# A two-layer transformer kernel: batch 0 of the second layer prepared inside the last batch of the first, routing ahead of batch 1's layout

## The chip, the cores and the metric

One core of a Trainium2 chip runs the whole program in one launch. The metric is the device time of one execution in microseconds; the median over the runs of a kernel is compared. Engines are named as in the profile: PE is TensorE (PEld its weight loads), DVE is VectorE, ACT is ScalarE, POOL is GpSimd, SP is SyncE, which here only issues transfers.

## What is computed

The input `x` has 4 batches of 512 tokens of width 128. Two layers follow each other, each with an attention and a feed-forward part that both read the same normalised input:

```
for layer in (0, 1):
    xn = layernorm(x)
    x  = x + attention(xn) + experts(xn)

attention 0: 16 heads, q = sigmoid(xn Wq), k = sigmoid(xn Wk), linear attention
             (k^T v, then q times that over q times the sum of k), Wfc, + xn, layernorm with gamma, beta
experts 0:   best one of 8 experts (silu(xs Wg) * (xs Wu)) Wd, xs = xn * sigmoid(best logit), plus one shared expert
attention 1: 16 query heads, 4 key heads of width 8, q and k divided by their length and rotated,
             causal softmax, Wo
experts 1:   best two of 8 experts, weighted by the softmax of their two logits
```

## The kernel before

All of `x` (2048 tokens as 16 chunks of 128) stays in SBUF. Every engine runs a queue written out by hand, one function for each engine; semaphores alone tie them together, and each engine takes its instructions strictly in the order of the code. So a wait at the head of a queue holds everything behind it.

**Layer 0** goes over the four batches `b`. For each, PE makes K·x for 8 pairs of heads (L957), denominators (L968), transposes (L972), `kvw` (L981), broadcasts the reciprocals of the denominators (L990) and multiplies q by `kvw` (L1000). DVE copies the results (L1384, L1385), makes the reciprocals (L1391 to L1403, semaphore `rd3_set`), scales q (L1406) and adds `xn` (L1418); `finish0` normalises and adds the result to `x`. Ahead of the last batch stands the first expert stage (`block_matmuls(pe, 0)`), 23 blocks of 128 sorted tokens. Within the last batch the idle places take the shared expert (`shared_unit` on PE and ACT, its products on POOL at L655 and L657, `shared_down` on PE at L917, `shared_add` on DVE at L504); POOL gathers the routed tokens' results into `xs`. `layer_norm1(b, m)` adds them to `x` and normalises `m` batches for layer 1 (semaphore `xn_done[1]`).

**Layer 1** is driven by two tables. PE and ACT go through 16 groups `gi` (4 batches of 4 key heads) of 5 score tiles `t`. At iteration (`gi`, `t`) PE issues the scores of the next tile (L1058, mask L1061), ACT its exponential (L801), and PE the steps of P·v that have become possible (L1076); `o_transposes(gi - 1)` (L1088) stands at `t` = 3, `divide(gi - 1)` on DVE (L1513, L1515) behind it, `ao_transposes` (L1094) and `wo_matmuls` (L1100) of the batch before at `g` = 1, `wo_add` (L1522) on DVE. `BEHIND` puts a **piece** behind such an iteration: `("x", b)` transposes normalised tokens (L1016), `("qkv", b, i)` projects half a batch (L1029) and DVE copies it out (`take_qkv`), `("tr", b, j)` transposes packed q (`j` < 4, L1038) or k (L1043) and ACT copies that out, `("logits",)` makes all routing logits (L1019), `("ranks",)` counts them (L830, L831). `FIRST` are the nine pieces of batch 0, ahead of group 0. `PACK` puts the four steps of packing a batch into DVE's queue: `pack_norm`, `pack_rotate`, `pack_q`, `pack_k` (L1447 to L1485); PE waits for the last two by the semaphore `packed`.

Routing: after `logits` DVE runs `choose(1)`, after `ranks` it runs `place(1)`, which ends with the slots of all tokens (L1296). POOL then scatters 32 times (L623) into DRAM, and after group 7 (`BLOCKS_AFTER`) PE runs the second expert stage, 39 blocks (L444 transposes, L457 gate and up, L474 down). Its weights are loaded by SP at L580 over those of layer 0, and POOL splits them into high and low parts (`split_experts`, L612, L614) and moves the down weights (L619). After the stage POOL gathers twice 16 times (L629), DVE adds the results in group 14.

```
            pe.wait_ge(o_out, gi + 1)
            if gi % G1 == 0 and gi >= G1:
                pe.wait_ge(wo_out, gi // G1)
            elif gi >= 1:
                pe.wait_ge(ao_set, gi)
```

These are the waits of `o_transposes(gi)`: the first group of a batch writes the bank that `wo_add` of the batch before has read.

## Time and profile before

| | us |
|---|---|
| median of 3 runs | 510.02 |
| lowest, highest | 506.49, 515.30 |
| the profiled execution | 507.06 |
| its span, first to last instruction | 504.9 |
| PE busy in the span | 431.5 |
| DVE busy | 308.2 |
| ACT busy | 230.1 |
| POOL busy | 142.4 |

The span is counted from the first instruction to the last; the execution's own time is 2.2 us longer. Times in the rows below are microseconds from the span's start. "Idle before" in brackets is how long the engine stood still ahead of an instruction, with what ended that. The granted clock is a share of TensorE's full 2.4 GHz, so 0.50 is its lower level of 1.2 GHz.

### The profile page before, as it was taken

Reading aid. Unit: us, or ns where it says so; the run is one execution under the profiler, and the core shown is the slowest. Engines: PE = TensorE matmul, PEld = TensorE weight load, DVE = VectorE, ACT = ScalarE, POOL = GpSimd, SP = SyncE. Lnnn points to the kernel's source line nnn. Section 1 sums busy time; section 2 is a strip of 40 time slices with the busy share of each in tenths; the row PEclk is TensorE's granted clock in tenths of the full one; section 3 lists DMA queues with packets and bytes.
Section 4 is the critical chain, followed back from the end, with each engine's and each line's share of the span. In section 5 each row is a group of like instructions: output and inputs, shape, how many; then the busy total and the mean of one; then the engine's idle time right before and its main releaser. Section 6 shows DMA issues by size and latency. Waiting matters only on the chain.

```text
span 504.9 us, 9470 instructions
## 1 busy us (share of the span) xinstructions
PE 431.5 (85%) x3189; PEld 310.4 (61%) x3193; DVE 308.2 (61%) x918; ACT 230.1 (46%) x385; POOL 142.4 (28%) x135
## 2 busy tenths in 40 slices
PE   0797989989997998986455599989889999899995
PEld 0776769669584766766433275555468887555553
DVE  5941484789733666788899874583857777210081
ACT  2352340430525553440043245765656666678873
POOL 1300000005713000688193000477600000377600
PEclk9998999999999999998965786989979999799999
DMA  8990000001100221001600000011123232111111
GB/s 255 363 370 1 1 0 1 2 0 32 54 22 26 80 78 38 22 28 32 256 0 1 1 1 1 28 48 54 42 58 87 84 85 71 43 54 53 48 47 39
DMA packets 37670, 31.62 MB, mean 63 GB/s; under 512 B 4224, under 2 KB 35328, under 8 KB 37376
## 3 DMA queue, kind: packets, MB, share of 16 engines
q1 hardware_dynamic: 31616, 22.20, 13.9%
q0 software_dynamic: 3072, 6.30, 4.2%
q10 hardware_dynamic: 2944, 2.59, 1.7%
q8 instruction: 27, 0.44, 0.4%
q14 instruction: 11, 0.09, 0.1%
HBM read 18.75 MB, written 12.32 MB: 62 GB/s over the span
## 4 chain that ended last, share of the span: by engine, by line
PE 62%; DVE 21%; POOL 6%; issue 5%; DMA 3%; ACT 2%; ACTq 0%; DVEq 0%; POOLq 0%
PE ps L824 8%; POOL sorted_x L623 6%; PE ps L457 6%; PE ps L474 6%; PE ps L1076 6%; PE ps L1058 5%; PE ps L451 4%; PE ps L957 3%; PE ps L1061 3%; PE ps L1000 3%; PE ps L466 3%; DMA arenaA<-in_wfc 3%; PE ps L444 2%; DVE arenaA L1406 2%; PE ps L968 2%
## 5 line engine op out<-in xcount | busy, mean ns | idle before, releaser
L801 ACT ACTIVATE arenaA<-ps 128x1024 f32<-128x1024 f32 x80 | 80.6, 1030 | 47.5 <-PE ps L1061 46.9
L629 POOL DMA_INDIRECT xs<-sorted_y,slot x32 | 31.7, 989 | 123.0 <-DMA sorted_y<-yb 114.3
L715 ACT ACTIVATE arenaA<-ps 128x1024 f32<-128x1024 f32 x32 | 32.8, 1026 | 69.7 <-PE ps L824 69.7
L1076 PE MATMUL ps<-arenaA,arenaC 128*32 128x256 f32 (+2 forms) x640 | 51.4, 419 | 0.0
L623 POOL DMA_INDIRECT sorted_x<-xn,slot x32 | 33.1, 1035 | 61.3 <-DVE slot L1296 51.9
L474 PEld LDWEIGHTS ps<-experts,aT 128*128 128x128 f32 x248 | 34.9, 191 | 20.3 <-issue 18.8
L522 DVE TENSOR_TENSOR act<-sg,ps 128x256 f32<-128x256 f32 x62 | 26.1, 421 | 34.1 <-ACT sg L394 33.1
L1058 PE MATMUL ps<-scores_in 24*128 24x512 f32 (+3 forms) x256 | 43.7, 401 | 3.0 <-ACT scores_in L706 1.5
L623 POOL DMA_INDIRECT sorted_x<-xs,slot x16 | 15.8, 986 | 105.5 <-DVE xs L1412 101.0
L474 PE MATMUL ps<-experts,aT 128*128 x248 | 39.3, 281 | 2.5 <-ACT aT L398 2.5
L824 PE MATMUL ps<-high,low 128*128 128x512 f32 x144 | 39.2, 410 | 0.0
L1058 PEld LDWEIGHTS ps<-scores_in 24*128 24x128 f32 x256 | 22.3, 202 | 24.6 <-issue 16.9
L394 ACT ACTIVATE sg<-ps 128x256 f32<-128x256 f32 x62 | 23.8, 384 | 23.0 <-PE ps L457 11.5
L398 ACT ACTIVATE aT<-ps 128x256 f32<-128x256 f32 x62 | 23.9, 385 | 21.3 <-PE ps L466 21.3
L957 PE MATMUL ps<-xn,arenaA 128*128 128x129 f32 x256 | 31.1, 284 | 1.7 <-DVE lg L1332 1.0
L1513 DVE RECIPROCAL rsum<-ps 128x16 f32<-128x16 f32 x16 | 4.1, 257 | 45.3 <-PE ps L1088 45.2
L957 PEld LDWEIGHTS ps<-xn,arenaA 128*128 128x128 f32 x256 | 30.5, 200 | 1.9 <-issue 1.9
L1061 PE MATMUL ps<-maskb,identb 128*128 128x128 bf16 x256 | 30.6, 237 | 0.0
L824 PEld LDWEIGHTS ps<-high,low 128*128 128x128 f32 x144 | 26.5, 189 | 5.6 <-ACT arenaB L746 0.2
L1000 PEld LDWEIGHTS ps<-arenaB,arenaA 128*128 128x128 f32 x256 | 29.1, 192 | 0.3
L1000 PE MATMUL ps<-arenaB,arenaA 128*128 128x128 f32 x256 | 29.2, 275 | 0.0
L524 DVE TENSOR_TENSOR act<-act,ps 128x256 f32<-128x256 f32 x62 | 26.1, 421 | 2.1
(195 smaller groups left out, 847.6 us busy)
## 6 DMA issues: line engine op xcount, KB each, us to landing
experts<-in_experts SPq DMA_DIRECT2D x2, 3072.0 KB, 14.6
xb<-sorted_x SPq DMA_DIRECT2D x62, 64.0 KB, 1.8
sorted_y<-yb SPq DMA_DIRECT2D x62, 64.0 KB, 1.6
sorted_x<-zero SPq DMA_DIRECT2D x1, 2496.0 KB, 23.9
sorted_x<-zero SPq DMA_DIRECT2D x1, 1472.0 KB, 17.0
x<-in_x SPq DMA_DIRECT2D x4, 256.0 KB, 6.2
out_x<-x SPq DMA_DIRECT2D x4, 256.0 KB, 2.3
const<-in_const ACTq DMA_DIRECT2D x1, 640.0 KB, 10.5
```

The lines of the kernel that those rows point to most:

```text
L457: out = nc.tensor.matmul(bank(2 + t % 2), x_part[:, t % 2, :].bitcast(F32R), w[:].bitcast(F32R)[:, bass.ds(at[t], GU)], start=first, stop= ...
L474: last = nc.tensor.matmul(bank(6 + t % 2)[:, 0:D], aT[:, t % 2, a * P:(a + 1) * P], experts[:, bass.ds(at[t] + (down0 + a * D), D)], start ...
L623: pool.indirect_dma_start(out=xs_dr[l][:, :], out_offset=bass.IndirectOffsetOnAxis(slot[l + k][:, c:c + 1], 0), in_=src(c), in_offset=None ...
L629: pool.indirect_dma_start(out=dst(c), out_offset=None, in_=y_dr[l][:, :], in_offset=bass.IndirectOffsetOnAxis(slot[l + k][:, c:c + 1], 0)) ...
L715: nc.scalar.activation(dst, pair_banks(n), fn).then_inc(unit_out, 1)
L801: nc.scalar.activation(pT[:, n % 4, :].rearrange("p (a n) -> p a n", a=2), pair_banks(n), ACT.Exp, scale=float(1.0 / np.sqrt(np.float32(HD ...
L824: out = nc.tensor.matmul(dst, lhs.bitcast(F32R), rhs.bitcast(F32R), start=first, stop=last)
L957: last = nc.tensor.matmul(dst, Ks[:, i, u * P:(u + 1) * P], xn[:, b * CPB + i, :], start=(i == 0), stop=(i == CPB - 1))
L1000: last = nc.tensor.matmul(bank(4)[:, i * D:(i + 1) * D], QT[:, b % 2, u, i * P:(i + 1) * P], kvw[:, u, :], start=(u == 0), stop=(u == PAIR ...
L1058: nc.tensor.matmul(banks[:, bk, col:col + w], kT[rows, b % 2, g // 2, kc * P:(kc + 1) * P], qT[rows, b % 2, 2 * (g // 2) + hh // 2, kc * P ...
L1061: last = nc.tensor.matmul(banks[:, bk, col:col + P], identb[:], maskb[:], start=False, stop=(hh, kc, bk, col) in TILES[t][-2:])
L1076: last = nc.tensor.matmul(bank(4 + gi % 2)[VW * hh:VW * hh + VW, q0:q1], v9[:, b * CPB + kc, g, :], pT[:, (gi * NT + t) % 4, c0:c0 + q1 - q0],
```

## The change

Five things move, and buffers are laid out anew so that they can.

1. In the last batch of layer 0, `shared_down(0)` goes ahead of K·x, `shared_add(0)` and `layer_norm1(0, 1)` ahead of the denominators on DVE. PE issues `("x", 0)` and both `("qkv", 0, i)` between the batch's own steps; DVE packs batch 0 right behind its scaling of q, in the buffer `experts`, which is free then.
2. The load of the second layer's experts waits until batch 0's last transposes (`tr`, 0, 5) and its v are out of that buffer. It brings the gate and up weights alone; a second transfer puts the down weights in place after the split, and POOL's copy of them goes.
3. `BEHIND`: `x`, `qkv` of batch 1, `logits` and `ranks` keep their sequence, but batch 1's six transposes come together at (3, 3), behind the ranks; batch 3's projections move behind the second expert stage, its transposes later.
4. `PACK`: batch 1 is packed from (2, 4), behind `place(1)`; batches 2 and 3 at (4, 4) to (5, 2) and (8, 4) to (9, 2).
5. ACT copies out the projections of batches 0 to 2 in place of DVE.

```diff
-        BEHIND = {
-            (0, 1): ("x", 1), (0, 2): ("qkv", 1, 0), (0, 3): ("qkv", 1, 1), (1, 2): ("x", 2), (1, 3): ("x", 3),
-            (1, 4): ("logits",), (2, 1): ("tr", 1, 0), (2, 2): ("tr", 1, 1), (2, 3): ("ranks",), (2, 4): ("tr", 1, 2),
...
+        BEHIND = {
+            (0, 2): [("x", 1)], (0, 3): [("qkv", 1, 0)], (0, 4): [("qkv", 1, 1)],
+            (1, 3): [("x", 2)], (1, 4): [("x", 3)], (2, 0): [("logits",)], (2, 4): [("ranks",)],
+            (3, 3): [("tr", 1, j) for j in range(6)], (4, 2): [("qkv", 2, 0)], (4, 4): [("qkv", 2, 1)],
...
+            (8, 1): [("qkv", 3, 0)], (8, 4): [("qkv", 3, 1)],
...
-        PACK = {(0, 4): (1, 0), (1, 0): (1, 1), (1, 1): (1, 2), (1, 2): (1, 3),
-                (4, 0): (2, 0), (4, 4): (2, 1), (5, 0): (2, 2), (5, 1): (2, 3),
-                (6, 2): (3, 0), (6, 4): (3, 1), (7, 0): (3, 2), (7, 4): (3, 3)}
+        PACK = {(2, 4): (1, 0), (3, 0): (1, 1), (3, 1): (1, 2), (3, 3): (1, 3),
+                (4, 4): (2, 0), (5, 0): (2, 1), (5, 1): (2, 2), (5, 2): (2, 3),
+                (8, 4): (3, 0), (9, 0): (3, 1), (9, 1): (3, 2), (9, 2): (3, 3)}
...
-            sp.dma_start(experts[:], experts1_d).then_inc(experts_in[1], 16)
+            sp.wait_ge(piece_ps, piece_no("tr", 0, 5))
+            sp.wait_ge(v_set, 1)
+            sp.dma_start(experts[:, 0:E * GU], experts1_d[:, 0:E * GU]).then_inc(experts_in[1], 16)
+            sp.wait_ge(experts_low, 4)
+            sp.dma_start(experts[:, 0:E * GU].rearrange("p (e n) -> p e n", e=E)[:, :, 0:2 * D],
+                         experts1_d[:, E * GU:].rearrange("p (e d) -> p e d", e=E)).then_inc(experts_set, 16)
...
+            pool.wait_ge(piece_ps, piece_no("qkv", 3, 1))
             gather(1, 1, lambda c: yg2[:, c, :])
...
+                if piece[0] == "qkv" and piece[1] in QKV_BY_ACT:
+                    take_qkv(piece[1], piece[2])
...
                 last.then_inc(kvw_ps, 1)
-                units(3, 5)
+                if not more:
+                    pe.wait_ge(layer1_in, 48)
+                    fill_piece(("x", 0))
+                units(3, 4)
+                if not more:
+                    fill_piece(("qkv", 0, 0))
+                    pe.wait_ge(den_out, B)
+                    fill_piece(("qkv", 0, 1))
+                units(4, 5)
                 pe.wait_ge(rd3_set, b + 1)
...
+                if b == B - 1:
+                    shared_add(v, 0)
                 v.wait_ge(xk_ps, b + 1)
...
                 sync()
+                if b == B - 1:
+                    layer_norm1(0, 1)
                 v.wait_ge(den_ps, b + 1)
...
                 if b == B - 1:
-                    shared_add(v, 0)
-                    layer_norm1(0, 1)
+                    for step in pack_steps:
+                        step(0)
...
+                    for piece in BEHIND.get((gi, t), ()):
+                        take_piece(piece)
+                    if (gi, t) == (2, 4):
+                        place(1)
                     if (gi, t) in PACK:
                         q, step = PACK[gi, t]
                         pack_steps[step](q)
-                    if (gi, t) == (2, 4):
-                        place(1)
```

The rows that follow are instructions in the order of the built programs; each program has its own line numbers.

On DVE in the last batch of layer 0, before: the copy of K·x (L1385), the denominators up to `rd` (L1391 to L1403), the scaling of q (L1406), then `shared_add(0)` and the start of `layer_norm1(0, 1)`.

```order
L1385 COPY arenaB<-ps 128x256
L1391 TENSOR_SCALAR arenaC<-ps 128x512
L1392 RECIPROCAL arenaC<-arenaC 128x512
L1395 CAST mid<-arenaC 128x512
L1396 SCALAR_TENSOR_TENSOR arenaC<-mid,const,arenaC 128x512
L1398 CAST mid<-arenaC 128x512
L1399 SCALAR_TENSOR_TENSOR arenaC<-mid,const,arenaC 128x512
L1403 CAST rd<-arenaC 128x512
L1406 TENSOR_TENSOR arenaA<-arenaA,ps 128x512 x8
L504 TENSOR_TENSOR x<-x,ps 128x512
L1340 TENSOR_TENSOR x<-x,xs 128x512
```

Now, from the last instructions of `layer_norm1(0, 1)` (L1258) on, with the first of `pack_norm(0)` (L1450) at the end:

```order
L1244 SCALAR_TENSOR_TENSOR ny<-nt,ny 128x4
L1258 TENSOR_SCALAR xn<-x,mv,ny 128x128 x4
L1523 TENSOR_SCALAR arenaC<-ps 128x512
L1525 RECIPROCAL arenaC<-arenaC 128x512
L1528 CAST mid<-arenaC 128x512
L1529 SCALAR_TENSOR_TENSOR arenaC<-mid,const,arenaC 128x512
L1531 CAST mid<-arenaC 128x512
L1532 SCALAR_TENSOR_TENSOR arenaC<-mid,const,arenaC 128x512
L1536 CAST rd<-arenaC 128x512
L1539 TENSOR_TENSOR arenaA<-arenaA,ps 128x512 x8
L1450 TENSOR_TENSOR experts<-experts 128x640
```

The normalisation stood behind the scaling of q and now stands ahead of the denominators; the packing of batch 0 follows the scaling at once.

On DVE at iteration (2, 4), before: the end of `place(1)` (L1294 to L1296), then `divide(2)` (L1513, L1515) and the copies of a projection of batch 2 (L1432 to L1437).

```order
L1294 TENSOR_TENSOR ra<-oh,pos 128x128
L1295 TENSOR_REDUCE first<-ra 128x16
L1296 CAST slot<-first 128x16
L1513 RECIPROCAL rsum<-ps 128x16
L1515 TENSOR_TENSOR arenaB<-ps,rsum 128x4x32
L1432 COPY arenaB<-ps 128x256
L1433 COPY arenaB<-ps 128x64
L1437 COPY arenaC<-ps 128x4x8 x2
```

Now the end of `place(1)` (L1353 to L1355) is followed by `pack_norm(1)`, of which these are the first five instructions:

```order
L1353 TENSOR_TENSOR ra<-oh,pos 128x128
L1354 TENSOR_REDUCE first<-ra 128x16
L1355 CAST slot<-first 128x16
L1450 TENSOR_TENSOR arenaB<-arenaB 128x640
L1451 TENSOR_REDUCE nv<-arenaB 128x80
L1239 TENSOR_SCALAR nt<-nv 128x80
L1240 TENSOR_SCALAR ny<-nt 128x80
L1242 SCALAR_TENSOR_TENSOR nt<-ny,nv 128x80
```

The 26 instructions that pack batch 1's q and k now come between `place(1)` and batch 2's work, with `divide(2)` among them.

On PE at iterations (3, 2) to (3, 4), before: scores (L1058) and masks (L1061), P·v (L1076), `o_transposes(2)` (L1088) and two of the six transposes of batch 1's k (L1043), one behind (3, 2) and one behind (3, 3).

```order
L1076 MATMUL ps<-arenaA,arenaC 32x256 x4
L1043 MATMUL ps<-const,arenaB 128x128 x4
L1076 MATMUL ps<-arenaA,arenaC 32x256 x4
L1058 MATMUL ps<-scores_in 128x256 x4
L1061 MATMUL ps<-maskb,identb 128x128 x4
L1088 MATMUL ps<-const,arenaC 128x128 x4
L1043 MATMUL ps<-const,arenaB 128x128 x4
L1058 MATMUL ps<-scores_in 128x512 x2
```

Now, with the same steps at other lines (`o_transposes(2)` L1148, transposes of q L1003, of k L1008):

```order
L1136 MATMUL ps<-arenaA,arenaC 32x256 x8
L1118 MATMUL ps<-scores_in 128x256 x4
L1121 MATMUL ps<-maskb,identb 128x128 x4
L1148 MATMUL ps<-const,arenaC 128x128 x4
L1003 MATMUL ps<-const,arenaB 128x128 x16
L1008 MATMUL ps<-const,arenaB 128x128 x8
L1118 MATMUL ps<-scores_in 128x512 x2
```

All six transposes, four of q and two of k, stand in one place, ahead of the first score tile of batch 1.

## Rows read from the trace of the kernel before

**Rows 1.** Busy time by stretch; columns: us, busy of each engine, granted clock, DMA share, GB/s.

```profile
284.00:312.00 28.00, 27.47 (x204) 16.93 (x205) 16.31 (x50) 12.63 (x16) 0.00 (x0) 0.68 0.01 1
...
321.00:364.00 43.00, 40.32 (x385) 22.47 (x382) 27.06 (x76) 26.95 (x35) 33.12 (x32) 0.92 0.15 49
```

**Rows 2.** TensorE in order of time, last batch of layer 0; start, us, idle before.

```profile
198.73 7.38 PE L957 MATMUL ps<-xn,arenaA 128*128 128x129 f32 x64 [0.69 <-DVE yb L530]
...
223.13 1.95 PE L917 MATMUL ps<-shdn,arenaA 128*128 128x128 f32 x16
...
224.92 7.31 PE L1000 MATMUL ps<-arenaB,arenaA 128*128 128x128 f32 x64
...
236.40 0.63 PE L1016 MATMUL ps<-const,xn 128*128 128x128 f32 x4 [4.17 <-DVE xn L1199]
...
256.89 3.80 PE L1038 MATMUL ps<-const,arenaB 128*128 128x128 f32 x16 [11.29 <-DVE arenaB L1475]
...
263.38 0.50 PE L1058 MATMUL ps<-scores_in 24*128 24x512 f32 x2 [0.83 <-ACT scores_in L706]
```

**Rows 3.** TensorE in order of time, from routing to the second expert stage.

```profile
291.95 0.66 PE L1016 MATMUL ps<-const,xn 128*128 128x128 f32 x4
...
312.18 0.22 PE L831 MATMUL ps<-ohb,onesb 128*128 128x128 bf16 x1
...
322.18 0.50 PE L1058 MATMUL ps<-scores_in 24*128 24x512 f32 x2 [0.72 <-ACT scores_in L706]
...
335.07 0.66 PE L1094 MATMUL ps<-const,arenaB 128*128 128x128 f32 x4 [1.55 <-DVE arenaB L1515]
...
367.10 0.99 PE L444 MATMUL ps<-const,xb 128*128 128x128 f32 x2 [3.44 <-DMA xb<-sorted_x]
...
368.35 0.79 PE L457 MATMUL ps<-high,xbT 128*128 x1 [0.25 <-DVE xbT_low L515]
```

**Rows 4.** VectorE in order of time, from the denominators to the last normalisation.

```profile
211.02 0.69 DVE L1391 TENSOR_SCALAR arenaC<-ps 128x512 f32<-128x512 f32 x1 [2.12 <-PE ps L968]
...
217.63 0.43 DVE L1403 CAST rd<-arenaC 128x512 bf16<-128x512 f32 x1
...
225.84 0.69 DVE L1340 TENSOR_TENSOR x<-x,xs 128x512 f32<-128x512 f32 x1
...
272.32 1.11 DVE L1199 TENSOR_SCALAR zt<-zt,mv,ny 128x128 f32<-128x128 f32 x4
...
281.68 2.14 DVE L1199 TENSOR_SCALAR xn<-x,mv,ny 128x128 f32<-128x128 f32 x8
```

**Rows 5.** VectorE in order of time, packing of batch 1.

```profile
286.90 0.82 DVE L1450 TENSOR_TENSOR arenaB<-arenaB 128x640 f32<-128x640 f32 x1
...
296.88 0.69 DVE L1475 TENSOR_TENSOR arenaB<-arenaB 128x512 fp32r<-128x512 f32 x1
...
298.13 0.36 DVE L1484 CAST arenaB<-arenaB 128x384 fp32r<-128x384 f32 x1
```

**Rows 6.** GpSimd in order of time, split of the second layer's experts.

```profile
251.78 1.68 POOL L612 CAST high<-experts 128x1024 fp32r<-128x1024 f32 x1 [10.15 <-DMA experts<-in_experts]
...
265.10 2.34 POOL L614 TENSOR_TENSOR low<-experts,high 128x1024 fp32r<-128x1024 f32 x1
```

**Rows 7.** VectorE in order of time, beside that split.

```profile
265.47 2.00 DVE L1208 TENSOR_SCALAR nv<-mv 128x8 f32<-128x8 f32 x1
...
267.50 0.17 DVE L1180 TENSOR_SCALAR nt<-nv 128x8 int32<-128x8 int32 x1
```

**Rows 8.** VectorE in order of time, last instruction of the second layer's placement.

```profile
320.31 0.17 DVE L1296 CAST slot<-first 128x16 int32<-128x16 f32 x1
```

**Rows 9.** TensorE alone by stretches of 6 us; columns as in rows 1.

```profile
336.00:342.00 6.00, 6.00 (x42) 0.50 0.19 57
```

**Rows 10.** TensorE in order of time, around attention group 9.

```profile
445.12 0.42 PE L1076 MATMUL ps<-arenaA,arenaC 128*32 128x128 f32 x8
...
452.13 0.61 PE L1088 MATMUL ps<-const,arenaC 128*128 128x128 f32 x4
```

More of the change, by code:

```diff
@@ L779, in _ @@
                 nc.scalar.activation(kvw.rearrange("p (a u) d -> p a (u d)", a=2), ps[:, 4:6, :], ACT.Copy).then_inc(kvw_out, 1)
-                units(3, 8)
+                if more:
+                    units(3, 8)
+                else:
+                    take_piece(("x", 0))
+                    units(3, 4)
+                    take_piece(("qkv", 0, 0))
+                    take_piece(("qkv", 0, 1))
+                    units(4, 8)
+            sc.wait_ge(pool_set, 5)
+            nc.scalar.activation(v9[:, 0:CPB, :, 0:HD], first_v, ACT.Copy).then_inc(v_set, 1)
+            for j in range(6):
+                take_piece(("tr", 0, j))
             sc.wait_ge(y_ps, B)
-            for piece in FIRST:
-                if piece == ("tr", 0, 0):
-                    sc.wait_ge(shy_ps, B)
-                take_piece(piece)
             for gi in range(GROUPS):
@@ L805, in _ @@
                     before = divmod(n - 1, NT)
-                    if before in BEHIND and t > 0:
-                        take_piece(BEHIND[before])
-                if (gi, NT - 1) in BEHIND:
-                    take_piece(BEHIND[gi, NT - 1])
+                    if t > 0:
+                        for piece in BEHIND.get(before, ()):
+                            take_piece(piece)
+                for piece in BEHIND.get((gi, NT - 1), ()):
+                    take_piece(piece)
                 if gi == G1 - 1:
@@ L1362, in finish0, with take_qkv @@
                 link(V.tensor_tensor(xb4, xb4, zt[:], ALU.add))
+            def take_qkv(b, i):
+                src = bank(piece_bank(piece_no("qkv", b, i)))[:, 0:2 * 192].rearrange("p (c n) -> p c n", c=2)
+                qk = qk_of(b)
+                tick(V.tensor_copy(qk[:, i * 256:(i + 1) * 256].rearrange("p (c n) -> p c n", c=2), src[:, :, 0:128]))
+                tick(V.tensor_copy(qk[:, 512 + i * 64:512 + (i + 1) * 64].rearrange("p (c n) -> p c n", c=2),
+                                   src[:, :, 128:160]))
+                c0 = b * CPB + 2 * i
+                for k in range(2):
+                    last = V.tensor_copy(v9[:, c0 + k, :, 0:HD], src[:, k, 160:192].rearrange("p (g d) -> p g d", g=G1))
+                    if k == 0:
+                        tick(last)
+                last.then_inc(piece_out, 1)
@@ L1487, in take_piece @@
             def take_piece(piece):
-                if piece[0] in ("x", "tr"):
+                if piece[0] in ("x", "tr") or piece[0] == "qkv" and piece[1] in QKV_BY_ACT:
                     return
@@ L1540, in add_experts @@
                     sync()
-            v.wait_ge(sh_act, 2 * B)
-            for piece in FIRST:
-                take_piece(piece)
-            shared_add(v, 1)
-            for step in pack_steps:
-                step(0)
-            shared_add(v, 2)
-            shared_add(v, 3)
+            for b in range(1, B):
+                shared_add(v, b)
             layer_norm1(1, 1, CPB)
```

366 lines of the change are left out of this document (195 added, 171 removed), and 4 rows, old and new, of the table BEHIND.

## Prediction

> **What bounds the kernel now.** I read the busy time by stretch first, then TensorE's instructions in order of time, then VectorE's. TensorE is the busiest engine, and in the two stretches after its restart it hardly rests: 27.5 of 28 us between 284 and 312, 40.3 of 43 us between 321 and 364, though in the first of them at a granted clock of 0.68 [rows 1]. In front of them it starves. After the last batch of layer 0 it waits 4.2 us for the first normalised batch and 11.3 us for the packed q of batch 0 [rows 2], both VectorE's work, and the first score tile comes at 263.38. From there three moments matter: the transposes of `x(2)` at 291.95, the count of ranks at 312.18, and the first gate/up matmul of the second expert stage at 368.35 [rows 3]. Between the last two stands a chain: `place`, 32 scatters on GpSimd, the first load. TensorE fills that time with attention groups and is not far from being the bound itself. So the change has to be judged in three pieces: when the ranks come, what lies between ranks and expert stage, and what lies behind it.
>
> **First piece: when the ranks come.** `shared_down(0)`, 1.95 us [rows 2], is moved ahead of the K·x matmuls, which ended at 198.73 + 7.38 = 206.1; they now end at 207.9. VectorE copied their result until 2.12 us before 211.02, that is 208.9 [rows 4]: 2.8 us after them, now 210.7. Here `layer_norm1(0, 1)` is put in. It took 10.4 us before, from 225.84 [rows 4] to the transposes that wait for it at 236.40 [rows 2], with four GpSimd multiplications beside it. The same neighbours are there again, a little more of it is free; I take 8.3 us, between 10.4 and 5.6 (an estimate for no neighbours: half of the 11.5 us that `finish0(3)` and the normalisation of eight chunks take below): 219.0. TensorE's `x(0)` and both `qkv` pieces fit behind that without cost, as VectorE goes on with the denominators: 211.02 to 218.06, 7.0 us [rows 4], plus 2 for GpSimd, so `rd3` at 228.0, 10 us later than before. From `rd3` to the last matmul group took 224.92 - 218.06 = 6.9 us, less 0.9 of `shared_down(0)`: VectorE is free at 234.0, and packs batch 0. Alone a pack takes 298.49 - 286.90 = 11.6 us [rows 5]; with 1.6 for GpSimd it ends at 247.2. TensorE meanwhile runs that group (7.31 us, plus 1.7 as it comes out of a wait) to 243.2 and three `shared_down`, 5.8 us, to 249.0. Batch 0's transposes up to the first score tile took 263.38 - 256.89 = 6.5 us [rows 2]: the first score tile stands at 255.5, 8 us earlier, and the 11.3 us wait is gone.
>
> VectorE then adds `y` (2 us), the three shared terms (the last waits until 249.0; done 251.2), normalises batch 1 (5.6 us, 256.8), runs `finish0(3)` and `layer_norm1(2, 2)`. These two took 283.82 - 272.32 = 11.5 us [rows 4] with GpSimd idle: 268.3. But the change also moves the load of the experts behind `tr(0, 5)`, at about 254. Two thirds of the bytes remain. The whole load took 10.2 us to GpSimd's first cast, and the eight GpSimd operations from there 267.44 - 251.78 = 15.7 us [rows 6]. With 8 us for the load (bounds 6.8, two thirds, and 10.2), the split of the experts now runs from 262 to 278, on top of `layer_norm1(2, 2)`. What that does is seen beside the split before: a tiny operation of 0.17 us took 2.00 [rows 7] while one GpSimd operation of 2.34 us was running [rows 6], and about two such operations pass for each of GpSimd's. `layer_norm1` has 12 in a chain, then eight larger ones. Thus the normalisation ends at about 280, not at 268. The Trainium skill (SBUF — State Buffer, Who interferes with whom) says that VectorE's copies, tensor-scalar operations and two-input operations share a port pair with GpSimd and that the second to issue fully blocks until the first is done, while operations of one input outside the two-port modes don't contend; by it the end is at 280, and by the free rows alone 268. I take 280. TensorE reaches `x(2)` at about 255.5 + 17 = 272 (estimate: a group is 7.0 us [rows 10], 1.75 groups, the start of the pipeline and three pieces), so it waits some 8 us there. From `x(2)` to the ranks took 20.2 us [rows 3]; two transposes of q (2.2 us) now come later and part of it runs faster, 16 us. Ranks at 296, 16 us earlier. Bounds: 25 earlier without the collision (272 + 15), 12 with a slow clock.
>
> **Second piece: ranks to expert stage.** Before, 368.35 - 312.18 = 56.2 us. `place` still takes until 320.48 [rows 8], 8.3 us behind the ranks, and the scatters start as before. But batch 1 is now packed behind `place`, and only then are its six transposes possible, all of them at iteration (3, 3). From the first instruction of a pack to its q is 297.57 - 286.90 = 10.7 us [rows 5]: q is there at ranks + 19.0. TensorE gets to (3, 3) at ranks + 6 to 8, so it waits 11 to 13 us. Six transposes with their copies, 4 to 6.5 us, and group 4's first score tile comes at ranks + 25; before it was 322.18, ranks + 10 [rows 3]: +15. From that tile to the wait of 3.44 us that ends at 367.10 [rows 3] were 363.66 - 322.18 = 41.5 us. Out of it go two `qkv` pieces (1.7 us), the stall of 1.55 us at 335.07 [rows 3] and 3 us that the half clock behind that stall cost (6 us of work at a granted 0.50 [rows 9]). Into it comes a new stall: batch 2 is packed from (4, 4) to (5, 2) without a pause, and `wo_add(0)` stands behind the first three steps in VectorE's queue; `o_transposes(4)` at (5, 3) waits for it. VectorE needs 1.0 + 10.7 + 0.7 = 12.4 us from (4, 4), TensorE 6.5 (7.0 less a transpose, rows 10): 5.9 us, and 2.3 at half clock. That gives 43.4, and the first gate/up comes 2.2 us behind it (0.9 us of waits and 368.35 - 367.10): ranks + 70.6, against 56.2: +14.5 (12 to 17). The scatters, done at ranks + 56, no longer decide.
>
> **Third piece: behind the expert stage.** Two `qkv` pieces more (1.7 us), and batch 3 is packed at (8, 4) to (9, 2) ahead of `wo_add(1)`, which `o_transposes(8)` at (9, 3) waits for: the same 5.9 us and 2.3. TensorE has no slack here. +9.9 (7 to 12). The gathers into `yg2` now wait for `qkv(3, 1)`, but follow 16 others; nothing. GpSimd's copy of the down weights is replaced by a transfer with more than 60 us to spare; nothing.
>
> Sum: -16 + 14.5 + 9.9 = +8.4 us on the profiled execution's 507.06 (span 504.9, 2.2 around it): 515.5. That execution is 0.6% under the median of the runs shown, 510.02.
>
> **The rivals.** (a) No collision of experts and `layer_norm1(2, 2)`: the load lands late or VectorE is early. For it: they are only some 2 us apart. Against it: the chain would have to be 6 us ahead. -25 + 24.4: 506.5. (b) The new waits are hidden, as TensorE's sequence has slack in the scatter's shadow, and the early routing is kept whole: expert stage at ranks + 58, and nothing but the two pieces behind it: -16 + 2 + 1.7, 495. Against it: 40.3 busy of 43 us [rows 1]. It would also be what remains if the rows on VectorE's queue mislead me. (c) Slower: the clock. After a stall of only 1.55 us at 335.07 the granted clock was 0.50 for 336 to 342 [rows 9]; the change makes three stalls of 6 to 13 us in the stretches that are the bound. If after each some 11 us of TensorE work run at half clock, each costs 5.5 us instead of 1 to 2.5: +8.5 more, 524. It decides from about 9 us of half clock per stall. The Trainium skill (TensorE: Matmul & The Clock Gate, HAM oscillation) says that a kernel which lets TensorE starve again and again pays the warm-up each time; by it the time is 524, by the trace's short half-clock stretches 515.5.
>
> **How the numbers follow.** Forecast 0.40, (a) 0.22, (b) 0.10, (c) 0.28. About 2% is what a measurement tells from no change here: 507.06 ± 10. Faster: (b) but for 0.01, and 0.03 of (a): 0.12. Slower: 0.23 of (c) and 0.10 of the forecast: 0.33. Same: 0.55. The range goes from 498, between (b) and (a), to 525, just over (c); the forecast's own, from its bounds, is 507 to 522.
>
> **What would show it.** Right: the wait of 11.3 us before batch 0's transposes is gone and the first score tile stands near 255; `place` is followed by the pack; a wait of 11 to 13 us before the transposes of batch 1, of about 6 us before `o_transposes(4)` and `o_transposes(8)`; GpSimd's casts of the experts beside `layer_norm1(2, 2)`, with operations of 1 to 2 us; gate/up about 70 us behind the ranks. Wrong: gate/up within 60 us of the ranks, or no wait at (5, 3) and (9, 3), or a normalisation that ends before 270.

## The result and the profile after

The changed kernel takes 523.64 us (median of 4 runs, 522.41 to 525.11); the kernel before, in runs beside it, 510.54. The ratio is 1.0285, with a 95% interval of 1.0216 to 1.0354: slower. The profiled execution takes 523.79 us, its span is 522.0, 17.1 us over the span before. (Here and below a median is over all runs, a ratio over undisturbed ones alone, so the two can differ by about a per cent; the trace of experiment 7 is of a disturbed run.)

Cut at the two moments of [rows 3], the ranks and the first gate/up matmul of the second expert stage, the spans compare like this (us):

| piece | before | forecast | after |
|---|---|---|---|
| ranks | 312.18 | -16 | 300.56: -11.6 |
| ranks to first gate/up | 56.2 | 70.6 (+14.5) | 373.97 - 300.56 = 73.4 (+17.2) |
| from there to the end | 136.55 | +9.9 | 522.0 - 373.97 = 148.0 (+11.5) |
| sum | 504.9 | +8.4 | +17.1 |

TensorE in order of time, after the change (start, duration, instruction; in brackets the wait ahead of it and what ended it):

```profile
252.81 0.50 PE L1118 MATMUL ps<-scores_in 24*128 24x512 f32 x2 [0.69 <-ACT scores_in L733]
...
277.37 1.09 PE L981 MATMUL ps<-const,xn 128*128 128x128 f32 x4 [6.59 <-DVE xn L1258]
...
300.56 0.31 PE L883 MATMUL ps<-ohb,onesb 128*128 128x128 bf16 x1
...
319.49 3.50 PE L1003 MATMUL ps<-const,arenaB 128*128 128x128 f32 x16 [9.93 <-DVE arenaB L1477]
...
325.01 0.50 PE L1118 MATMUL ps<-scores_in 24*128 24x512 f32 x2 [0.69 <-ACT scores_in L733]
...
347.16 1.08 PE L1148 MATMUL ps<-const,arenaC 128*128 128x128 f32 x4 [5.55 <-DVE x L1595]
...
373.97 0.49 PE L478 MATMUL ps<-high,xbT 128*128 x1 [0.67 <-DVE xbT_low L538]
...
463.78 1.09 PE L1148 MATMUL ps<-const,arenaC 128*128 128x128 f32 x4 [5.80 <-DVE x L1595]
```

These answer to [rows 2, 3, 10]. The 11.3 us wait for the packed q is gone, and the first score tile stands at 252.81 instead of 263.38. Four waits stand in the rest: 6.59 us ahead of `x(2)`, 9.93 ahead of batch 1's transposes at (3, 3), 5.55 ahead of `o_transposes(4)` and 5.80 ahead of `o_transposes(8)`. All four are ended by VectorE, whose queue shows why (the rows answer to [rows 4, 5, 7, 8]):

```profile
269.01 2.22 DVE L1242 SCALAR_TENSOR_TENSOR nt<-ny,nv 128x8 f32<-128x8 f32 x1
...
275.08 2.14 DVE L1258 TENSOR_SCALAR xn<-x,mv,ny 128x128 f32<-128x128 f32 x8
...
291.60 0.29 DVE L1568 COPY lg<-ps 128x128 f32<-128x128 f32 x1 [13.89 <-PE ps L984]
...
308.53 0.83 DVE L1450 TENSOR_TENSOR arenaB<-arenaB 128x640 f32<-128x640 f32 x1
...
318.65 0.69 DVE L1477 TENSOR_TENSOR arenaB<-arenaB 128x512 fp32r<-128x512 f32 x1
...
345.72 0.69 DVE L1477 TENSOR_TENSOR arenaB<-arenaB 128x512 fp32r<-128x512 f32 x1
346.33 0.68 DVE L1595 TENSOR_TENSOR x<-x,ps 128x512 f32<-128x512 f32 x1
```

`layer_norm1(2, 2)` ends at 277.2, since its tiny operations take up to 2.22 us. Then VectorE has nothing to do for 13.89 us, until the logits; only behind `place` does it pack batch 1 (308.53), and TensorE waits for that q (318.65). At 346.33 `wo_add(0)` follows straight behind the q of batch 2.

GpSimd beside that normalisation (it answers to [rows 6]): the operation of 2.38 us ends at 271.21, and VectorE's of 2.22 us at 271.23.

```profile
260.85 1.04 POOL L640 CAST high<-experts 128x1024 fp32r<-128x1024 f32 x1 [16.24 <-DMA experts<-in_experts]
...
268.83 2.38 POOL L642 TENSOR_TENSOR low<-experts,high 128x1024 fp32r<-128x1024 f32 x1
```

The waits alone don't make the 17.1 us. TensorE by one long stretch, from 196 us to the end; the columns are the stretch's length, the busy time with the number of records, the granted clock, and the DMA engines' share and GB/s. First the kernel before, then the changed one:

```profile
196.00:504.90 308.90, 263.40 (x2133) 0.89 0.16 49
```

```profile
196.00:522.00 326.00, 275.05 (x2133) 0.85 0.16 46
```

The same 2133 records take 275.05 us of busy time instead of 263.40: 11.65 us more for the same work, at a lower granted clock. Idle time rose from 45.5 (308.90 - 263.40) to 50.95 (326.00 - 275.05), by 5.45 only: the change took waits out around the start of the second layer and put about as many into what follows. So two thirds of the loss is TensorE's clock: 76.0 us of its work from 196 us on ran at the lower of its two levels, 0.50 (1.2 GHz), against 51.6 us in the kernel before. Stretches at that level behind the four waits, in their order (columns as above):

```profile
277.40:300.60 23.20, 23.20 (x130) 0.50 0.09 32
...
319.40:322.60 3.20, 3.11 (x14) 0.50 0.15 49
...
347.00:360.00 13.00, 12.84 (x78) 0.50 0.15 45
...
463.80:469.40 5.60, 5.60 (x36) 0.50 0.19 47
```

The first goes on to 308.9 and holds 31.5 us of work in all, behind a wait of 6.59 us; the longest wait, 9.93 us, has the shortest stretch behind it. How long the half clock lasts does not follow from how long the wait was.

### The profile page after: what moved, and what is told of

It is laid out like the page before. It is cut to its first block, busy times and chain, and to the rows that moved or that the text cites. A ratio compares the mean times of both kernels' runs of the same rounds, so it can differ in the third digit from the quotient of the medians.

```text
span 522.0 us, 9473 instructions
## 1 busy us (share of the span) xinstructions
PE 443.6 (85%) x3189; PEld 315.0 (60%) x3193; DVE 305.2 (58%) x894; ACT 234.1 (45%) x404; POOL 141.2 (27%) x134
## 4 chain that ended last, share of the span: by engine, by line
PE 63%; DVE 28%; ACT 3%; issue 3%; DMA 2%; ACTq 0%; DVEq 0%
PE ps L1136 8%; PE ps L876 7%; PE ps L495 6%; PE ps L1118 6%; PE ps L478 5%; PE ps L472 4%; PE ps L1121 4%; PE ps L1048 3%; PE ps L1101 3%; PE ps L487 3%; DVE nt L1242 2%; DMA arenaA<-in_wfc 2%; DVE arenaA L1539 2%; PE ps L1148 2%; PE ps L1003 2%
## 5 line engine op out<-in xcount | busy, mean ns | idle before, releaser
L1136 PE MATMUL ps<-arenaA,arenaC 128*32 128x256 f32 (+2 forms) x640 | 56.7, 454 | 0.0
L1118 PE MATMUL ps<-scores_in 24*128 24x512 f32 (+3 forms) x256 | 46.9, 427 | 4.2 <-ACT arenaA L852 1.8
L1118 PEld LDWEIGHTS ps<-scores_in 24*128 24x128 f32 x256 | 23.9, 217 | 27.3 <-issue 16.3
L1121 PE MATMUL ps<-maskb,identb 128*128 128x128 bf16 x256 | 31.9, 245 | 0.0
L1101 PE MATMUL ps<-arenaB,arenaA 128*128 128x128 f32 x256 | 30.7, 283 | 0.9 <-DVE arenaA L1539 0.9
L1101 PEld LDWEIGHTS ps<-arenaB,arenaA 128*128 128x128 f32 x256 | 30.5, 199 | 1.4 <-issue 1.2
L1048 PEld LDWEIGHTS ps<-xn,arenaA 128*128 128x128 f32 x256 | 30.5, 200 | 1.0 <-issue 1.0
L876 PEld LDWEIGHTS ps<-high,low 128*128 128x128 f32 x144 | 26.8, 191 | 5.4
L876 PE MATMUL ps<-low,high 128*128 128x512 f32 x96 | 27.5, 436 | 0.0
```

The costliest lines, as they stand in the source:

```text
L876: out = nc.tensor.matmul(dst, lhs.bitcast(F32R), rhs.bitcast(F32R), start=first, stop=last)
L1048: last = nc.tensor.matmul(dst, Ks[:, i, u * P:(u + 1) * P], xn[:, b * CPB + i, :], start=(i == 0), stop=(i == CPB - 1))
L1101: last = nc.tensor.matmul(bank(4)[:, i * D:(i + 1) * D], QT[:, b % 2, u, i * P:(i + 1) * P], kvw[:, u, :], start=(u == 0), stop=(u == PAIR ...
L1118: nc.tensor.matmul(banks[:, bk, col:col + w], kT[b % 2][rows, g // 2, kc * P:(kc + 1) * P], qT[b % 2][rows, 2 * (g // 2) + hh // 2, kc * P ...
L1121: last = nc.tensor.matmul(banks[:, bk, col:col + P], identb[:], maskb[:], start=False, stop=(hh, kc, bk, col) in TILES[t][-2:])
L1136: last = nc.tensor.matmul(bank(4 + gi % 2)[VW * hh:VW * hh + VW, q0:q1], v9[:, b * CPB + kc, g, :], pT[:, (gi * NT + t) % 4, c0:c0 + q1 - q0],
```

## The experiments

The theory: the waits come from the order of VectorE's queue and from GpSimd's split beside `layer_norm1(2, 2)`, and each is paid with its own length and a stretch at the half clock. The rivals: the waits only stand in for others; the clock has nothing to do with them; other parts of the change (the copies by ScalarE, the moved projections) cost the time. Unless it says otherwise, each experiment edits the changed kernel; ratios are to the kernel before.

**1. Batch 1 packed ahead of the routing.**

```diff
-        PACK = {(2, 4): (1, 0), (3, 0): (1, 1), (3, 1): (1, 2), (3, 3): (1, 3),
+        PACK = {(0, 4): (1, 0), (1, 0): (1, 1), (1, 1): (1, 2), (1, 2): (1, 3),
```

> One part undone: the four pack steps of batch 1 stand again ahead of the routing in VectorE's queue (behind tiles (0,4) to (1,2)), where VectorE of the changed kernel stands idle for 13.9 us; all else as changed. Theory (VectorE's queue order makes the wait, and the wait is paid in full): the 9.9 us wait of TensorE ahead of batch 1's transposes is gone, the first tile of group 4 comes about 17 us behind the ranks instead of 24.5, and the program takes 515 to 517 us. First rival (the wait only stood in for another one): a wait of 5 us or more appears at the transposes or at the next o_transposes, and the time stays at 522 to 525. Second rival (the half clock, not the wait, is what costs): the wait goes, but TensorE stays at the half clock through group 4, and the gain is 3 to 5 us, 519 to 521.

Measured: 513.04 us, ratio 1.0103 (1.0059 to 1.0146), span 507.3. TensorE:

```profile
297.97 0.22 PE L883 MATMUL ps<-ohb,onesb 128*128 128x128 bf16 x1
...
306.55 2.72 PE L1003 MATMUL ps<-const,arenaB 128*128 128x128 f32 x12 [2.62 <-DVE arenaB L1588]
...
311.37 0.50 PE L1118 MATMUL ps<-scores_in 24*128 24x512 f32 x2 [0.69 <-ACT scores_in L733]
...
356.65 0.50 PE L478 MATMUL ps<-high,xbT 128*128 x1 [0.67 <-DVE xbT_low L538]
```

The wait is 2.62 instead of 9.93 us, and now for `divide(2)`, which stands behind `place`. Group 4 starts 13.4 us behind the ranks, the first gate/up comes 58.7 behind them instead of 73.4. That is 14.7 us for a wait that shrank by 7.3, so part of the gain is clock: TensorE reached the transposes 6.0 us behind the ranks instead of 9.0, which in the changed kernel ran at 0.50 up to 308.9. The time is some 2 us below the 515 to 517 expected. The first rival is out, and the second too.

**2. Batches 2 and 3 packed behind `wo_add`.**

```diff
-                (4, 4): (2, 0), (5, 0): (2, 1), (5, 1): (2, 2), (5, 2): (2, 3),
-                (8, 4): (3, 0), (9, 0): (3, 1), (9, 1): (3, 2), (9, 2): (3, 3)}
+                (5, 2): (2, 0), (5, 3): (2, 1), (5, 4): (2, 2), (6, 0): (2, 3),
+                (9, 2): (3, 0), (9, 3): (3, 1), (9, 4): (3, 2), (10, 0): (3, 3)}
```

> One part turned round: the pack steps of batches 2 and 3 start behind wo_add in VectorE's queue (from tile (5,2) and from tile (9,2)) instead of ahead of it; transposes and all else as changed. Theory: the waits of 5.6 us ahead of o_transposes(4) and 5.8 us ahead of o_transposes(8) are gone, with the half clock that follows each (about 6 and 2 us of excess), and the program takes 505 to 510 us; the first gate/up comes about 62 us behind the ranks instead of 73.4, and what stands behind it takes 139 to 142 us instead of 148. First rival (waits are paid without the clock): 512 to 513. Second rival (the pack steps are now late for the transposes at (6,0) and (10,0)): the waits reappear there, 520 to 525.

Measured: 527.21 us, ratio 1.037 (1.0326 to 1.0414): my expectation was wrong. What the second rival said happened, and the time is above even its 520 to 525 us. The waits moved from the `o_transposes` to the transposes of batches 2 and 3 and grew:

```profile
352.21 1.09 PE L1003 MATMUL ps<-const,arenaB 128*128 128x128 f32 x4 [7.44 <-DVE arenaB L1477]
...
468.70 1.09 PE L1003 MATMUL ps<-const,arenaB 128*128 128x128 f32 x4 [7.47 <-DVE arenaB L1477]
```

**3. GpSimd's split behind `layer_norm1(2, 2)`.**

```diff
             pool.wait_ge(experts_in[1], 16)
+            pool.wait_ge(xn_done[1], B)
             split_experts()
```

> One wait added: POOL's splitting of the second layer's expert weights starts only when layer_norm1(2,2) is done; the load itself stays where it is. Theory (the split running beside it doubles layer_norm1(2,2)): that normalisation takes 8 to 9 us instead of 17.6, its tiny operations 0.17 to 0.2 us instead of up to 2.2, x(2) follows at 270 to 271 us without the 6.6 us wait, and the stretch from x(2) to the ranks, now without a wait ahead of it, takes 14 to 17 us instead of 23.2: the time is 509 to 514 us. First rival (the normalisation is long for another reason, its gathers or its own length): nothing changes, 522 to 525. Second rival (what is won ahead of the ranks is given back, since POOL's split then runs beside VectorE's choice and ranks): x(2) is earlier by 6 to 8 us, the ranks by less than 4, and the time is 519 to 523.

Measured: 511.39 us, ratio 1.006 (1.0027 to 1.0093), span 509.3, as the theory had it. VectorE, then TensorE:

```profile
261.31 1.22 DVE L1400 TENSOR_TENSOR x<-x,xs 128x1024 f32<-128x1024 f32 x1
...
266.56 0.17 DVE L1245 SCALAR_TENSOR_TENSOR ny<-nt,ny 128x8 f32<-128x8 f32 x1
...
267.36 2.14 DVE L1259 TENSOR_SCALAR xn<-x,mv,ny 128x128 f32<-128x128 f32 x8
```

```profile
271.34 0.60 PE L982 MATMUL ps<-const,xn 128*128 128x128 f32 x4
...
287.93 0.31 PE L884 MATMUL ps<-ohb,onesb 128*128 128x128 bf16 x1
```

The normalisation takes 8.2 us (261.31 to 269.50) instead of 17.6, every tiny operation 0.17; `x(2)` comes 6.0 us earlier, without a wait. From there to the ranks it is 16.6 us instead of 23.2, since TensorE came at full clock. So the collision cost 12.6 us of the ranks, half of it by the clock.

The clock fell all the same, only later, and without a wait. The routing logits (32 matmuls), then two stretches of 2 us:

```profile
275.46 3.74 PE L985 MATMUL ps<-wg,arenaA 128*128 128x8 f32 x32
```

```profile
278.00:280.00 2.00, 2.00 (x19) 0.87 0.00 0
280.00:282.00 2.00, 2.00 (x18) 0.50 0.00 0
```

It fell at 279.5, just behind the logits, and stayed at 0.50 to 296.5, with TensorE busy throughout. The kernel before has the same: logits from 296.18 to 301.14, clock 0.50 from 298.4 to 312.1, and no wait in the 10 us ahead. So it is in all nine traces in which TensorE was at full clock when the logits began (the kernel before, experiments 1, 3, 4 and 7 to 11): the clock fell during them or at most 0.4 us behind their end. In the other four it was at 0.50 already. No run takes the logits out or moves them, so it is not shown that they are the cause; but the half clock does not come from waits alone.

**4. Work in place of standing still.** Transposes of a constant into a free bank stand ahead of the four waits: 40 before `x(2)`, 45 before batch 1's transposes, 34 and 36 before the two `o_transposes`.

```diff
+            def fill_clock(k):
+                for i in range(k):
+                    nc.tensor.transpose(bank(7)[:, 0:P], wo[:], ident)
...
+                    if b == 2:
+                        fill_clock(40)
                     pe.wait_ge(xn_done[1], b + 1)
```

> No wait is touched; ahead of the four waits (x(2), batch 1's transposes, o_transposes(4), o_transposes(8)) TensorE gets 40, 45, 34 and 36 transposes of a constant into a free bank, which nobody reads: work in place of standing still. Theory (each wait is followed by a stretch at the half clock, which is what the prediction undersized): the waits end at the same places relative to VectorE, but the stretches behind them run at full clock: x(2) to ranks 15 to 17 us instead of 23.2, o_transposes(4) to first gate/up 19 to 21 us instead of 26.8, and the time is 506 to 512 us. Rival (the half clock doesn't come from the waits): the stretches behind keep clock 0.5 and the time stays at 522 to 526, or rises by what the fills overshoot.

Measured: 518.62 us, ratio 1.022 (1.017 to 1.0269): between both, with an interval that overlaps that of the changed kernel. TensorE behind `o_transposes(4)` and behind `o_transposes(8)`:

```profile
342.00:364.00 22.00, 19.05 (x205) 1.00 0.11 31
456.00:472.00 16.00, 16.00 (x112) 0.58 0.20 54
```

Ahead of `x(2)` 2.23 us of the wait were left. Behind it the clock was at the half level for 3.4 us, came back, and fell again at 285.2 within the logits, for 20.5 us: from `x(2)` to the ranks it is 19.8 us, not the 15 to 17 expected. At (5, 3) the fill kept the clock, and from there to the first gate/up it is 21.3 us instead of 26.8. At (9, 3) the clock was at the half level a little later all the same, although what was left of the wait was 1.93 us. Standing still has a part in it, but is not all of it.

**5. The pack cut at `wo_add`.** The norm stays ahead of it, the rest goes behind.

```diff
-                (4, 4): (2, 0), (5, 0): (2, 1), (5, 1): (2, 2), (5, 2): (2, 3),
-                (8, 4): (3, 0), (9, 0): (3, 1), (9, 1): (3, 2), (9, 2): (3, 3)}
+                (4, 4): (2, 0), (5, 2): (2, 1), (5, 3): (2, 2), (5, 4): (2, 3),
+                (8, 4): (3, 0), (9, 2): (3, 1), (9, 3): (3, 2), (9, 4): (3, 3)}
```

> The pack of batches 2 and 3 is cut at wo_add: its norm (6.8 us) stays ahead of wo_add in VectorE's queue, rotation, q and k (some 5 us) go behind it; transposes as changed. Theory (the two waits at o_transposes are the part of the pack that stands ahead of wo_add and is not yet done): each falls from 5.6 and 5.8 us to 1 to 2 us, since the norm ends some 1.7 us behind TensorE's arrival, and the transposes at (6,0) and (10,0) wait less than 1 us; the time falls by 7 to 8 us, to 514 to 517 us, and by up to 8 more if the half clock goes with the waits. Rival (as with the pack wholly behind wo_add, the wait only moves to the transposes): 2 us or less of gain, 521 to 525.

Measured: 516.38 us, ratio 1.017 (1.010 to 1.024), in the range expected. The two waits, and TensorE behind the first of them:

```profile
344.79 1.09 PE L1148 MATMUL ps<-const,arenaC 128*128 128x128 f32 x4 [1.75 <-DVE x L1595]
...
458.36 0.63 PE L1148 MATMUL ps<-const,arenaC 128*128 128x128 f32 x4 [1.98 <-DVE x L1595]
```

```profile
345.00:361.00 16.00, 16.00 (x94) 0.50 0.15 45
```

Of 5.55 and 5.80 us, 1.75 and 1.98 remain. That is what of the pack still stands ahead of `wo_add`. The 7.6 us that these two waits lost are about what the span lost (522.0 to 514.6), but in part by chance: two waits that the edit does not touch, ahead of `x(2)` and of batch 1's transposes, were 7.55 and 13.39 us here, 4.4 us more. And the half clock did not shrink with the wait: 16 us and more of it stand behind the wait of 1.75 us, none behind that of 1.98.

**6. All packs early.** Experiment 1, and batch 2 projected at (3, 0), (3, 1) and packed from (3, 2), batch 3 projected at (5, 0), (5, 1), ahead of the expert stage.

```diff
-            (3, 3): [("tr", 1, j) for j in range(6)], (4, 2): [("qkv", 2, 0)], (4, 4): [("qkv", 2, 1)],
+            (3, 0): [("qkv", 2, 0)], (3, 1): [("qkv", 2, 1)], (3, 3): [("tr", 1, j) for j in range(6)],
+            (5, 0): [("qkv", 3, 0)], (5, 1): [("qkv", 3, 1)],
...
-            (8, 1): [("qkv", 3, 0)], (8, 4): [("qkv", 3, 1)],
...
+                (3, 2): (2, 0), (3, 3): (2, 1), (3, 4): (2, 2), (4, 0): (2, 3),
+                (5, 3): (3, 0), (5, 4): (3, 1), (7, 3): (3, 2), (7, 4): (3, 3)}
```

> VectorE's queue put in order for all three batches: pack(1) ahead of the routing as in the first experiment; batch 2 projected at (3,0), (3,1) and packed at (3,2) to (4,0); batch 3 projected at (5,0), (5,1) and packed at (5,3), (5,4), (7,3), (7,4), so nothing of a pack stands between a wo_matmuls and its wo_add. The split of the expert weights still runs beside layer_norm1(2,2). Theory: all three waits (9.9, 5.6, 5.8 us) are gone; the first gate/up comes 56 to 59 us behind the ranks (the scatters and the block's load bound it from below, as in the kernel before), what stands behind it takes 137 to 141 us, and the time is 490 to 498 us, 2 to 4% faster than before the change. Rival (the time is TensorE's half clock whatever waits there are): the waits go but stretches of 0.5 elsewhere keep the time at 502 to 508.

Measured: 502.99 us, ratio 0.9921 (0.9886 to 0.9956). The structure came out as expected, the time as the rival had it. TensorE in order of time, and as one stretch:

```profile
300.06 0.31 PE L883 MATMUL ps<-ohb,onesb 128*128 128x128 bf16 x1
...
357.84 0.49 PE L478 MATMUL ps<-high,xbT 128*128 x1 [0.67 <-DVE xbT_low L538]
```

```profile
196.00:498.40 302.40, 271.90 (x2132) 0.87 0.17 50
```

Both waits at the `o_transposes` are gone, and the one at (3, 3) is 2.8 us; the first gate/up comes 57.8 us behind the ranks, the end 140.6 behind it. Idle time is down to 30.5 us (302.40 - 271.90), but busy time is still 271.90 for the work that took 263.40 before: the waits were worth what I thought, the clock kept its part. Of that part, 17.1 us at 0.50 (424.6 to 441.7, TensorE busy throughout) stand at the end of the expert stage, where no single wait is over 0.9 us; in the kernel before it is 6.8 us there.

**7. The split on ScalarE and VectorE.** On top of experiment 6, ScalarE makes the rounded copies at (2, 0) to (2, 3), VectorE subtracts behind `place`.

```diff
-            split_experts()
...
+                    if gi == 2 and t < 4:
...
+                        nc.scalar.activation(high[:, cols].bitcast(F32R), experts[:, cols], ACT.Copy).then_inc(experts_high, 1)
...
                         place(1)
+                        for i in range(4):
+                            v.wait_ge(experts_high, i + 1)
+                            cols = slice(i * E * GU // 4, (i + 1) * E * GU // 4)
+                            V.tensor_tensor(low[:, cols].bitcast(F32R), experts[:, cols], high[:, cols],
+                                            ALU.subtract).then_inc(experts_low, 1)
```

> The kernel with all packs early, and the split taken from POOL: ScalarE makes the rounded copies behind the exponentials of (2,0) to (2,3), VectorE subtracts behind place (four of 1.2 us). Theory: nothing runs beside layer_norm1(2,2), which takes 8 to 9 us; x(2) comes 8 to 10 us earlier than in the kernel with the packs alone, the ranks 5 to 10 us earlier, and the time is 482 to 491 us. Rival (pack(1), now with a shorter hole ahead of the logits, delays the choice): the ranks gain less than 4 us, 487 to 495.

Measured: 501.89 us (four runs, 493.24 to 505.94), ratio 0.9785 (0.9676 to 0.9895). In the profiled execution, one of 503.24 us, the ranks came at 289.44, 10.6 us earlier than in experiment 6, but the median missed both ranges: four subtractions and the norm of batch 2 now stood ahead of `divide(2)`, which batch 1's transposes wait for.

```profile
309.34 2.89 PE L1006 MATMUL ps<-const,arenaB 128*128 128x128 f32 x12 [12.23 <-DVE arenaB L1591]
```

I had made the same mistake as the change.

**8. GpSimd's split later, with all packs early.** Experiments 3 and 6 together.

> The kernel with all packs early, and POOL's split held back until layer_norm1(2,2) is done, as in the third experiment. Theory (POOL's split slows VectorE's small operations whatever they are): the normalisation is short, but pack(1), which now runs beside the split, takes 16 to 22 us instead of 11.5 and holds up the choice behind it; the ranks come within 4 us of those of the kernel with the packs alone, and the time is 488 to 498 us, more than that of the kernel whose split is on ScalarE and VectorE. Rival (it is only the normalisation's shapes that suffer): pack(1) takes 11 to 13 us, and the time equals that of the kernel with the split on ScalarE and VectorE within 3 us.

Measured: 495.04 us, ratio 0.977 (0.9703 to 0.9838). VectorE in the pack, then GpSimd:

```profile
269.06 0.82 DVE L1451 TENSOR_TENSOR arenaB<-arenaB 128x640 f32<-128x640 f32 x1
...
271.00 2.28 DVE L1241 TENSOR_SCALAR ny<-nt 128x80 int32<-128x80 int32 x1
...
274.34 2.41 DVE L1244 TENSOR_TENSOR nt<-nt,ny 128x80 f32<-128x80 f32 x1
...
291.03 0.36 DVE L1488 CAST arenaB<-arenaB 128x384 fp32r<-128x384 f32 x1
```

```profile
270.86 2.37 POOL L642 TENSOR_TENSOR low<-experts,high 128x1024 fp32r<-128x1024 f32 x1
```

The pack takes 22.3 us (269.06 to 291.39) instead of the 11.6 of [rows 5]: what the split did to the normalisation it does to the pack, and the ranks (296.18) come only 3.9 us earlier than in experiment 6. That it would be slower than experiment 7 did not show: the ratios, 0.977 and 0.9785, don't tell the two apart, as that one had its own new wait.

**9. Experiment 7 with the subtractions and the norm of batch 2 behind `divide(2)`.**

```diff
-                (3, 2): (2, 0), (3, 3): (2, 1), (3, 4): (2, 2), (4, 0): (2, 3),
+                (3, 3): (2, 0), (3, 4): (2, 1), (4, 0): (2, 2), (4, 1): (2, 3),
...
                         place(1)
+                    if (gi, t) == (3, 3):
                         for i in range(4):
```

> The kernel with all packs early and the split on ScalarE and VectorE, with the norm of batch 2 and the four subtractions moved behind divide(2), which batch 1's transposes wait for. Theory (VectorE's queue order makes the wait): the 12.2 us wait ahead of batch 1's transposes falls to 1 to 3 us; the first gate/up comes 56 to 59 us behind the ranks, bounded by the scatters, instead of 68.5; the time is 485 to 493 us, 3 to 4% under the kernel before. Rival (the half clock fills what the wait leaves): the wait goes, but the gate/up stays 62 us or more behind the ranks, and the time is 495 to 500.

Measured: 491.75 us, ratio 0.967 (0.9601 to 0.9739), faster than both kernels. TensorE:

```profile
288.48 0.22 PE L886 MATMUL ps<-ohb,onesb 128*128 128x128 bf16 x1
...
344.90 0.41 PE L465 MATMUL ps<-const,xb 128*128 128x128 f32 x1 [4.38 <-DMA xb<-sorted_x]
...
346.08 0.79 PE L478 MATMUL ps<-high,xbT 128*128 x1
```

```profile
196.00:483.80 287.80, 256.43 (x2133) 0.93 0.18 53
```

The first gate/up comes 57.6 us behind the ranks, and what it waits for is the scatters and the block's load, as in the kernel before [rows 3]. The first normalisations inside the last batch, batch 0 packed early and the copies by ScalarE are all in it. So those parts together don't stand in the way of a kernel 3% faster than the one before; what each of them is worth alone, no run shows.

**10 and 11. One wait in the kernel before.** Eight products into a free buffer hold up `wo_add(1)`; experiment 11 also puts 36 transposes ahead of the wait on TensorE, as in experiment 4.

```diff
+                    if g == 1 and b == 2 and t == 2:
+                        v.wait_ge(wo_ps, b)
+                        for i in range(8):
+                            link(V.tensor_tensor(tB, tA, tA, ALU.mult))
                     if g == 1 and b >= 1 and t == 2:
                         wo_add(b - 1).then_inc(wo_out, 1)
```

> The kernel before the change, with one wait added and nothing else: eight products of 128x640 into a free buffer stand on VectorE between wo_matmuls(1) and wo_add(1), so that o_transposes(8) at (9,3) waits 5 to 6 us, as in the changed kernel. Measures the price of such a wait in a place that ran at full clock from there to the end. Theory (a wait costs itself and a half-clock stretch behind it): 8 to 12 us more than before (ratio 1.016 to 1.024), with a stretch of 8 to 16 us at clock 0.5 behind the wait. Rival (a wait costs its own length): 5 to 6 us more (ratio 1.010 to 1.012), and the clock stays at 1.0.

> The same added wait, with 36 transposes of a constant into a free bank ahead of it on TensorE, some 5 us of work that nobody reads. Theory (the half clock comes from standing still): the clock stays at 1.0 behind it, 5 to 6.5 us more than before (ratio 1.010 to 1.013). Rival (the stretch comes whether or not TensorE stands still there): a stretch at 0.5 all the same, 8 to 12 us more.

Measured: 515.52 us, ratio 1.0151 (1.0092 to 1.0211), and 515.03 us, ratio 1.0132 (1.0079 to 1.0185). The ratios don't tell the two apart, nor theory from rival; the profiles say more. TensorE in experiment 10:

```profile
367.17 0.79 PE L457 MATMUL ps<-high,xbT 128*128 x1
...
455.79 1.09 PE L1088 MATMUL ps<-const,arenaC 128*128 128x128 f32 x4 [5.98 <-DVE x L1522]
```

From the first gate/up to the end it is 510.2 - 367.17 = 143.0 us, 6.5 more than before for a wait of 5.98. Behind the wait the clock was at 0.50 for 3.5 us, not the 8 to 16 of the theory, and from there to the end it is 510.2 - 455.79 = 54.4 us against 504.9 - 452.13 = 52.8 before [rows 10]: the half clock cost 1.6 us. (Ahead of the wait 1.1 us less was lost than before, so the sum is 6.5.) With the fill (experiment 11) 2.05 us of the wait were left, the clock stayed at 1.00 behind it, and these two stretches are 141.4 and 52.8 us: here, work in place of standing still took the half clock away, as expected. That its span is still the longer one has its cause more than 100 us ahead of the edit, where the instructions are those of the kernel before: the half clock that begins in the logits lasted 34.1 us there, in the kernel before 13.7. TensorE from 296 to 336, in the kernel before, then in experiment 11:

```profile
296.00:336.00 40.00, 37.73 (x326) 0.83 0.06 17
```

```profile
296.00:336.00 40.00, 39.31 (x252) 0.57 0.05 17
```

## Why the prediction was wrong, point by point

- **Batch 0's wait goes, first score tile near 255.** Right: 252.81; the 11.3 us wait is gone.
- **The experts' split beside `layer_norm1(2, 2)`, end at 280, a wait of 8 us.** Right: it ended at 277.2 and the wait was 6.59; experiment 3 shows the cause, and experiment 8 that it is not the normalisation's own. The Trainium skill (SBUF — State Buffer, Who interferes with whom) says that whichever of VectorE and GpSimd issues first holds the shared port pair for its whole instruction, and the other blocks; the traces agree: 0.17 us became 2.22 and ended within 0.02 us of GpSimd's operation. Rival (a), no collision, is out.
- **From `x(2)` to the ranks 16 us.** This is the step that failed most: 23.2 us, all of it at clock 0.50. "Part of it runs faster" counted on more full clock than before, right behind a wait of 8 us that the forecast itself had put there. It priced 2.3 us of half clock behind each of the two waits at the `o_transposes` and none behind this one. Where the wait was absent, in experiment 3, the term was 16.6. That the ranks missed by 4.4 us and not by 7.2 is luck: the normalisation ended 2.8 us ahead of the 280 forecast.
- **Ranks to expert stage 70.6 us.** The waits of 11 to 13 and 5.9 us were 9.93 and 5.55, in the places forecast, and experiments 1 and 5 show that VectorE's order makes them. The first was shorter as TensorE, at half clock, came 9.0 us behind the ranks and not 6 to 8. The 2.3 us for the half clock behind the second was too little: 12.84 us of work ran at 0.50 from 347 to 360, some 6 us. In sum 73.4.
- **Behind the stage +9.9 us.** The wait of 5.9 us was 5.80, and the 5.6 us of work at 0.50 behind it cost 2.8, about the 2.3 forecast. The sum is +11.5 and not +9.9; what the forecast had left out is the half clock at the end of the expert stage, 10.0 us of work (438.6 to 448.9) instead of 6.7. Experiment 6, without the wait, took the piece to 140.6, +4.1.
- **What decided.** The three pieces missed by 4.4, 2.7 and 1.6 us, 8.7 in all, each on the side of the half clock. That was rival (c), priced at 524, and the time is 523.64; but that the price fits so well is luck. Three waits at 5.5 us instead of 1 to 2.5 would be 9.0 to 13.5 us more, not its 8.5, and it leaves out the wait ahead of `x(2)`. Its mechanism, some 11 us at half clock behind each wait, holds only in part: the stretches held 31.5, 3.1, 12.8 and 5.6 us of work, and the first of them contains the logits, at which the clock fell in other kernels without a wait. A wait of 5.98 us alone cost 1.6 us beside its own length (experiment 10), while in experiment 6 busy time stayed at 271.90 us with two of the four waits gone and the others down to 4.4 and 2.8. The Trainium skill (TensorE: Matmul & The Clock Gate, HAM oscillation) says that a kernel which lets TensorE starve repeatedly pays the way back to the full clock each time; the trace agrees in that a half-clock stretch stands behind each of the four waits, of 3.1 to 31.5 us.
- **Rival (b), waits hidden.** Out: the four waits stand in the trace, and experiment 6, which took two of them out and shortened the others, gained 23.6 us of span, 20.45 of it idle time.
- **Open:** what sets how long TensorE stays at the half level, and whether the logits bring it about. Work in place of a wait took it away at (5, 3) in experiment 4 and at (9, 3) in experiment 11, but not at (9, 3) in experiment 4.

## What to carry to other kernels

Moving a step in one engine's queue is priced by what then stands behind it: here the early work was won, and lost again because three steps that TensorE needed (batch 1's pack, two `wo_add`) came behind long ones, and because GpSimd's split came to run beside a normalisation; list those waiters, and put each long step into a hole that the profile shows, as VectorE's 13.89 us up to the logits. Take TensorE's busy time for the same work as a term of its own beside its idle time: it can change by more than the waits do. And a split of weights on GpSimd belongs away from any chain of tiny VectorE operations on the path, or on other engines.
